# Low weights of the last 64 channels held over 128 rows in the split products of three attention stages

**Trace summary.** The page is one execution under the profiler, slowest core; times in us unless marked ns, Lnnn a source line. Parts: engine busy times, 40 slices in busy tenths (PEclk is TensorE's granted clock), DMA queues, the critical chain, the costliest instruction groups (busy, mean ns, idle before and its releaser), DMA issues. The chain is left out here.

```text
span 2528.2 us, 29504 instructions
## 1 busy us (share of the span) xinstructions
PE 1917.3 (76%) x9252; PEld 1481.6 (59%) x9252; DVE 1253.9 (50%) x2697; ACT 714.7 (28%) x1290; POOL 735.5 (29%) x627
## 2 busy tenths in 40 slices
PE   5887777679915979797936898897628988349994
PEld 3554555579903868686823757666516656337773
DVE  1224444554447878787844654645344444361112
ACT  0112111246602434343414243442102212002331
POOL 0005424324406212121210220211007666412330
PEclk9558888879956989898967889988558879658997
DMA  3003000021131000000010000000023223301112
GB/s 64 0 0 123 26 7 7 7 71 55 50 101 52 1 0 0 0 0 0 0 49 1 1 0 0 0 0 3 2 60 113 77 91 98 39 21 30 37 37 78
DMA packets 72184, 82.21 MB, mean 33 GB/s; under 512 B 28056, under 2 KB 54766, under 8 KB 71855
## 3 DMA queue, kind: packets, MB, share of 16 engines
q1 hardware_dynamic: 63412, 64.93, 9.2%
q0 software_dynamic: 6912, 15.34, 2.0%
q10 hardware_dynamic: 1787, 1.02, 0.2%
HBM read 69.53 MB, written 11.75 MB: 32 GB/s over the span
## 5 line engine op out<-in xcount | busy, mean ns | idle before, releaser
L1802 POOL TENSOR_TENSOR product_lo<-product,product_hi 128x456 fp32r<-128x456 f32 x96 | 115.6, 1205 | 357.9 <-ACT product_hi L1928 357.9
L532 POOL TENSOR_TENSOR kblock<-qkT,c_mask 128x228 f32<-128x228 f32 (+1 forms) x128 | 108.4, 885 | 338.2 <-DVE qkT L2300 234.1
L143 POOL TENSOR_TENSOR norm_rstd<-norm_var_eps,minus_half 114x4 f32<-114x4 f32 x35 | 38.6, 1103 | 499.3 <-DVE norm_var_eps L131 499.0
L2018 DVE TENSOR_TENSOR_SCAN state<-decay,drive 128x456 f32<-128x456 f32 x96 | 160.8, 1675 | 8.7
L615 DVE TENSOR_REDUCE negmax<-psum 114x6 f32<-114x684 f32 x96 | 83.5, 870 | 148.4 <-PE psum L556 148.4
L574 PEld LDWEIGHTS psum<-vals,probsT 114*114 114x114 f32 x1152 | 129.4, 187 | 19.5 <-issue 7.8
L574 PE MATMUL psum<-vals,probsT 114*114 114x17 f32 (+1 forms) x1152 | 132.0, 259 | 11.1 <-ACT probsT L606 7.9
L597 ACT ACTIVATE probs<-probs 114x684 f32<-114x684 f32 x96 | 74.0, 771 | 211.3 <-DVE probs L619 211.3
L1934 ACT ACTIVATE decay<-psum,decay_rate 128x452 f32<-128x452 f32 x96 | 61.2, 637 | 221.9 <-PE psum L1871 221.9
L556 PE MATMUL psum<-kblock,qkT 128*114 128x228 f32 (+2 forms) x384 | 101.0, 409 | 9.9 <-POOL kblock L532 5.0
L541 PE MATMUL psum<-c_ident 128*114 128x384 f32 x256 | 100.3, 515 | 0.0
(11 more groups left out here) (498 smaller groups left out, 5038.9 us busy)
## 6 DMA issues: line engine op xcount, KB each, us to landing
mix_staged<-i_w_dram SPq DMA_DIRECT2D x32, 288.0 KB, 3.0
plane_raw<-b_w_dram SPq DMA_DIRECT2D x16, 384.0 KB
mix_staged<-i_w_dram SPq DMA_DIRECT2D x16, 384.0 KB, 5.5
back<-rows_out SPq DMA_DIRECT2D x16, 342.0 KB
plane_raw<-b_w_dram SPq DMA_DIRECT2D x8, 576.0 KB
mixed<-i_w_dram SPq DMA_DIRECT2D x16, 288.0 KB
mixed<-i_w_dram SPq DMA_DIRECT2D x8, 384.0 KB
mix_staged<-i_w_dram SPq DMA_DIRECT2D x16, 192.0 KB, 3.4
```

The lines of the kernel that those rows point to most:

```text
L532: ins = pool.tensor_tensor(att.kblock[:, b, c, :, :], kT[:, c, cols(b)].unsqueeze(1).to_broadcast(shape), att.mask[:, :].unsqueeze(2).to_b ...
L1802: pool.tensor_tensor(product_lo[:, j % 2, :], product[:, j % 2, :], product_hi[:, j % 2, :].bitcast(F32), ALU.subtract).then_inc(s["produc ...
L2018: v.tensor_tensor_scan(state[:, :], decay[:, k, :], drive[:, :], 0.0, ALU.mult, ALU.add)
```

**Starting point.**

| what | value |
|---|---|
| time, median of 3 runs (lowest to highest) | 2533.06 us (2526.63 to 2547.58) |
| profiled execution, its own time / span | 2529.94 us / 2528.2 us |
| mean granted TensorE clock | 0.809 |
| TensorE matmul busy / weight loads busy | 1917.3 us (76%) / 1481.6 us (59%) |
| VectorE / ScalarE / GpSimd busy | 1253.9 us (50%) / 714.7 us (28%) / 735.5 us (29%) |

**Reference program.**

```python
# L0 attention (first stage touched)
qkv = jnp.einsum('bnd,de->bne', x, W_qkv) + b_qkv
# L1 feed-forward slot: gated heads (second stage touched)
gates = jax.nn.softmax(x @ wg_w, axis=-1)
qkv = (x @ qkv_w + qkv_b).reshape(B, N, 3, H, HD)
q = _layernorm(q, q_norm_w, q_norm_b)
k = _layernorm(k, k_norm_w, k_norm_b)
# L3 attention: rotary heads (third stage touched)
q = (hidden_states @ wq.T + bq) * scaling
k = hidden_states @ wk.T + bk
v = hidden_states @ wv.T + bv
```

**Modification.** The low weights become one tile of 128 rows and two planes; the second plane holds the low weights of the last 64 channels twice, and the fifth matmul takes all 128 rows of `x.rest`. It so also adds the product of the low weight with the low activations. The two subtractions that make the low weights become one over both planes.

```diff
--- before.py
+++ after.py
@@ -194,8 +194,7 @@
     def __init__(self, sb, name, columns):
         self.raw = sb(f"{name}_raw", [128, 2, columns])
         self.hi = sb(f"{name}_hi", [128, 2, columns], F32R)
-        self.lo = sb(f"{name}_lo", [128, columns], F32R)
-        self.lo_rest = sb(f"{name}_lo_rest", [REST, columns], F32R)
+        self.lo = sb(f"{name}_lo", [128, 2, columns], F32R)
 
     def load(self, sp, source, loaded):
 
@@ -208,9 +207,7 @@
         return act.activation(self.hi[:, :, :], self.raw[:, :, :], ACT.Copy)
 
     def low(self, v):
-        v.tensor_tensor(self.lo[:, :], self.raw[:, 0, :], self.hi[:, 0, :].bitcast(F32), ALU.subtract)
-        return v.tensor_tensor(self.lo_rest[:, :], self.raw[0:REST, 1, :], self.hi[0:REST, 1, :].bitcast(F32),
-                               ALU.subtract)
+        return v.tensor_tensor(self.lo[:, :, :], self.raw[:, :, :], self.hi[:, :, :].bitcast(F32), ALU.subtract)
 
 
 class SplitColumns:
@@ -234,18 +231,18 @@
 
     pe.matmul(out, w.hi[:, 0, m], x.hi[:, :], start=True, stop=False)
     pe.matmul(out, w.hi[:, 0, m], x.lo[:, :], start=False, stop=False)
-    pe.matmul(out, w.lo[:, m], x.hi[:, :], start=False, stop=False)
+    pe.matmul(out, w.lo[:, 0, m], x.hi[:, :], start=False, stop=False)
     pe.matmul(out, w.hi[:, 1, m], x.rest[:, :], start=False, stop=False)
-    return pe.matmul(out, w.lo_rest[:, m], x.rest[0:REST, :], start=False, stop=True)
+    return pe.matmul(out, w.lo[:, 1, m], x.rest[:, :], start=False, stop=True)
 
 
 def product_by_rows(pe, out, x, t, w, m, more=False):
 
     pe.matmul(out, x.hi[:, t], w.hi[:, 0, m], start=True, stop=False)
-    pe.matmul(out, x.hi[:, t], w.lo[:, m], start=False, stop=False)
+    pe.matmul(out, x.hi[:, t], w.lo[:, 0, m], start=False, stop=False)
     pe.matmul(out, x.lo[:, t], w.hi[:, 0, m], start=False, stop=False)
     pe.matmul(out, x.rest[:, t], w.hi[:, 1, m], start=False, stop=False)
-    return pe.matmul(out, x.rest[0:REST, t], w.lo_rest[:, m], start=False, stop=not more)
+    return pe.matmul(out, x.rest[:, t], w.lo[:, 1, m], start=False, stop=not more)
```

**After the run.** The kernel now needs 2.6% less time.

The kernel after the change takes 2471.97 us at the median (2469.01 to 2475.36), the kernel before 2537.89 us beside it (2526.63 to 2547.58): a ratio of 0.974, 95% interval 0.970 to 0.979, some 66 us.

What follows compares the result with a forecast made beforehand. The prediction took TensorE as the limit where the change acts. Savings of 8 us (first stage), 12 (rotary), 10 (gated), 4 (products by rows) and 4 (gate products), about 38 us together, gave 2496 us, range 2482 to 2512.

Steps and rivals of the forecast that it cites:

- The mechanism of the stall: Products of columns: weight loads unhidden when row count changes; steps fall to 0.21 us, saving 0.34 us per product, upper clock.
- the first attention as 16 products of columns: First stage, mostly at the lower clock: 16 products of columns save about 0.5 us each, 8 us.
- the way to a slower kernel: Gated and rotary products: denser work throttled, up to 68 us more, about 2560 us; slower by over 1% given 0.02.
- The products by rows: Products ending in a one-row bias matmul: about 0.1 us each, 64 of them, perhaps 4 us reaching the end.
- The gated columns: Gated stage, 48 products: first seven or eight per turn give about 0.3 us each, 10 us; the last buy nothing.
- The gate products: Gated stage: the 16 small gate products win 0.2 to 0.3 us each, 4 us.
- the rotary stage: 32 products of columns save 0.34 to 0.5 us each, 12 us; VectorE follows closely but ends with them.

**Why the prediction was right in its sign and too small in its size.**

The main cause. A change of the row count between neighbouring matmuls costs TensorE a stall, and all such stalls inside the products of the three stages went, as predicted; but in the first attention more of the work also came to lie at the upper clock once they were gone, and that the prediction did not price. With the rows made equal in this stage alone, the kernel took 2505.5 us instead of 2540.7 us, 35 of the 66 us. In the profiles that stage gave 19 to 30.5 us. The stalls by themselves are 8 us of it, measured in a turn in which both forms had the upper clock (2.04 us a turn); the other 11 to 22 us go with the clock. With the stalls all left in and the clock raised by extra matmuls whose results nothing uses, the stage's products took 47.9 us instead of 59.6 to 69.9 us.

- **The mechanism of the stall was right.** The prediction read the late starts around the 64-row matmul (0.30, 0.38 and 0.29 us where 0.21 us is usual) as weight loads that are not hidden when the row count changes. After the change the three are 0.20 to 0.21 us. With the 64-row matmuls kept and only run together, four to a group, those behind the second follow at 0.20 to 0.21 us and last 366 ns, as those of 128 rows do, while the step behind the first takes 0.29 us and the step back to 128 rows 0.30 us. The weight loads bear it out: a 128-row load starts one step ahead of its matmul (1325.29 us for a matmul at 1325.49 us), the 64-row one together with it (both at 1360.09 us). But the unhidden load, some 0.08 us at each change, is only half of the stall; the other half is that the load itself starts some 0.09 us late. The Trainium skill, "TensorEngine Tiling (Array Packing)", section "Key Properties", says that a change of tiling mode drains TensorE; the traces here fit that, with these 0.09 us at each change at the upper clock, but no run shows what TensorE does in them, or that 64 rows count as another mode.

- **The step that failed most: the clock was held fixed.** The prediction priced the first attention as 16 products of columns at 0.5 us of stall at the lower clock, 8 us, and saw the clock only as the way to a slower kernel, with denser work throttled. The size of the stall was right (a product took 2.39 us instead of 1.90 us at the lower clock), but the clock went the other way. Of the products' time in this stage, 12, 21 and 37% lay at the upper clock in three profiles with the 64-row matmuls, 57 and 60% in two without them. In the first turn the granted clock of the kernel before had been 0.50 from the first product to the end of the turn; after the change it was 0.50 for the first 5.4 us and 1.00 for the next 10 us. The products of the values, which come behind those of the columns, took 18.5 us in four turns instead of 28.0 to 33.6 us, although their own stalls are only 3 us of that at the upper clock. With the 64-row matmuls of the columns only run together, and the values' instructions untouched, the values took 24.8 us. The Trainium skill, "TensorE: Matmul & The Clock Gate", section "What's actually happening", says of the clock that "the default state is throttled, and activity releases the throttle"; the traces agree in tendency, with the shares above. The stalls do not hold the clock down every time: in one profile with all of them in place it rose 5.9 us after the first product.

- **The products by rows were sized at half.** The prediction gave them 0.1 us each, on the ground that a one-row bias matmul follows and keeps its change of rows. But the step from 64 rows to one row was itself longer (0.27 us) than that from 128 rows to one (0.19 us). At the upper clock such a product fell from 1.35 to 1.18 us in the first attention. In the gated stage the values' products lost 5.7 us and the heads behind them gave 3.3 us back, where the prediction let about 4 us through for all stages together.

- **The gated columns were sized at 10 us and gave 17.8 us in the two profiles.** The prediction let only the first seven or eight of the twelve products of a turn count, since TensorE waits behind them for ScalarE and VectorE. But the period of a product with its variance matmul fell from 2.19 to 1.80 us up to the eleventh product; only the step to the twelfth grew, mostly from 3.73 to 4.51 us, and TensorE's waits for ScalarE's logarithms from 5.9 to 9.8 us in all. So the limit was real, and put too early. The 0.39 us a product, where 0.3 us was put down, was undersized too. The savings differ from turn to turn: 2.9, 6.8, 2.5 and 5.6 us, and the larger two are turns in which the kernel before had taken some 2 to 3 us longer for the same instructions. The gate products were right at 4 us. With only this stage changed the kernel took 2525.43 us (ratio 0.994, 17 us less by the medians) and the stage 391.6 us against 416.5 us or more.

- **In the rotary stage the path was wrong, and the size is open.** The prediction let the whole gain of its products through, 12 us, with VectorE behind them as the only follower. In the two profiles the products won 15.7 us and the stage some 6 us: from GpSimd's first key block of a turn to its variance root for the next turn is a chain of 50 to 52 us that the change does not touch, so the gain behind the rotated keys ends in a wait. With only this stage changed its four turns took 281.8 us instead of 288.2 to 295.3 us, and the kernel 2529.48 us, 13 us less by the medians (5 to 21). So 12 us may be right in size, but not by the path that the prediction gave.

What stays open: the first attention's gain is 19 to 30 us in the profiles by the execution one compares with, since its unchanged form took 128 to 139 us. In the gated stage 29 periods at the upper clock in both profiles and 32 products of the values make 17 us by stalls alone, and the longer last steps and the heads give some 8 us back; the other 15 us, in the gate products and the first products of each turn, were not separated into stall and clock.

**What to carry to other kernels.**

Keep the row count of neighbouring matmuls equal, or gather those that differ: the extra rows cost nothing here (a step of 0.20 to 0.21 us either way), each change cost some 0.17 us at the upper clock. When a change closes small gaps in a run of matmuls that the profile shows at the lower clock, price it twice, once at the old clock and once with the clock rising inside that run, and look at what comes behind it. Then follow, stage by stage, which engine sets the next turn; in one of three stages here a chain on GpSimd took back about half or more of what TensorE had won.

**What the hardware showed that was not expected.**

- Stalls of 0.11 to 0.24 us (at the lower clock) in otherwise unbroken matmul work went with less time at the upper clock: 12 to 37% of the first attention's products in three profiles with them, in one a whole turn at 0.50 (66 to 98 us), and 57 and 60% in two without them.
- A 64-row matmul of 456 columns among its like takes 366 ns and a step of 0.20 to 0.21 us, just as one of 128 rows: half the rows save nothing.
- With identical instructions the first attention took 139.1, 135.0 and 128.2 us in three profiles, with a mean granted clock of 0.54, 0.55 and 0.61 over the same 136 us; one profile of such a stage is one draw.
